# Routing tables of a mixture-of-experts kernel: two assignments side by side in place of eight

## The chip, the cores and the metric

The kernel runs on one core of a Trainium2 chip. The metric is the device time of one execution in microseconds (us); lower is better. The engines are named as the profile names them: PE is TensorE's matrix multiply, PEld its weight load, DVE is VectorE, ACT is ScalarE, POOL is GpSimd, SP is the queue that issues most DMAs. L819 is line 819 of the kernel.

## The reference, cut to what matters

```python
x = x + 0.5 * ffn(layernorm(x))
x = x + mamba(layernorm(x))
x = x + 0.5 * ffn(layernorm(x))

def ffn(x):                       # 2048 tokens of 128 numbers
    h = x + layernorm(x, g1, b1) @ attn_w.T
    t = layernorm(h, g2, b2)
    logits = t @ gate_w.T         # 8 experts
    top_vals, top_idx = top_k(logits, 2)
    rw = softmax(top_vals)
    out = sum over the two chosen experts e of rw[e] * (silu(t @ gate_proj[e].T) * (t @ up_proj[e].T)) @ down_proj[e].T
    return h + out
```

The mixture of experts (the ffn) is computed twice, with a state-space layer between. What concerns us is the routing: from `top_idx`, which rows of `t` go to which expert.

## The kernel before, in words

The 2048 tokens lie as 16 tiles (`NT`) of 128 (`P`), so there are `NA` = 32 columns of assignments (2 choices x 16 tiles), each with one assignment per partition. The experts' work is done in `STEPS` = 39 steps; a step takes 128 rows of one expert. Every assignment has a slot number, 0 to 39 x 128 - 1: its low 7 bits are the place in the step, its high bits the step. The kernel must invert this: for each slot, which token sits in it. It does so by matrix products over one-hot tables.

In each of the two passes of `ffn(r)` this happens in the following order:

- DVE computes the slot of each assignment (L1198 to L1211), and writes it as bf16 numbers into `slot_h`: row 0 the low bits, row 1 the step.
- DVE fills four tables of bf16 zeros and ones, which lie one behind another in the memory of `dtu` (so the profile calls all of them dtu): `high_hot` (L1219: is this the step of the assignment; 39 x 32 = 1248 numbers a partition), `high_of` (L1221 and L1222: the same times the lane, and times the tile's number; 1248 numbers each), and `low_hot` (L1224: is this the place; 128 x 32 = 4096 numbers, in four instructions of 1024, one per group of eight assignment columns). `counted` holds the numbers 0 to 127, each repeated, so that the comparison has a row to read; POOL writes it once a pass with the iota of L424. It lies in the memory of `c_row`.
- After each of the four L1224 the semaphore `hot_ready` rises. PE waits for it, and multiplies for each of the eight columns `low_hot[:, g, :, i]` (the stationary operand, 128 x 128) by `high_of[:, :, g, :, i]` (the moving operand, 2 x 39 = 78 columns), adding all 32 into one PSUM tile (L819).
- Meanwhile DVE works out the expert of each step (L1228 to L1232), then waits for PE (`found_ready`) and turns the sums into `dest` and `source` (L1236 to L1238). The last of these raises `plan_ready`.
- `plan_ready` releases POOL, which gathers rows (L435), ACT, which copies expert weights (L587), and PE, which begins the experts' steps (L828, L838, L849).

The order of the work is the order of the code on each engine; the waits on semaphores are written by hand. The tables are stored with the eight columns of a group innermost (`GC` = 8): the number for place n and column i of group g is at (g, n, i). So what DVE writes is contiguous, its operand `slot_h` is read in runs of eight, and one column of a table, as PE reads it, has its numbers 16 bytes apart.

Of the kernel before, what the change touches and what calls it, by code (L numbers as in the profile page):

```python
# [8 lines left out]
BF16 = mybir.dt.bfloat16  # L9
U32 = mybir.dt.uint32  # L10

P = 128
# [3 lines left out]
NG = NT // GT  # L16
# [12 lines left out]
EPS = 1e-5  # L29
TOPK = 2  # L30
NA = TOPK * NT
GC = NA // NG


RING = 4
STEPS = (TOPK * NT * P - NE) // P + NE
# [8 lines left out]
C_ROWS = 4  # L45
# [20 lines left out]
def macaron(nc, a, out):  # L66
    ctx = ExitStack()
    with ctx:
        def sb(name, shape, dt=F32):
            return ctx.enter_context(nc.sbuf_tensor(name, shape, dt))  # L70

        def sem(name):
            return ctx.enter_context(nc.semaphore(name))


        bank = ctx.enter_context(nc.psum_tensor("bank", [P, 8, 512], F32))
# [44 lines left out]
        slot_h = sb("slot_h", [P, 2, NA], BF16)  # L121
# [21 lines left out]
        dtu = sb("dtu", [P, NH, NT * P])  # L143

        hots = dtu[:].rearrange("p h n -> p (h n)").bitcast(BF16)
        low_hot = hots[:, 0:NA * P].rearrange("p (g n c) -> p g n c", g=NG, c=GC)
        high_hot = hots[:, NA * P:NA * (P + STEPS)].rearrange("p (g n c) -> p g n c", g=NG, c=GC)
        high_of = hots[:, NA * (P + STEPS):NA * (P + 3 * STEPS)].rearrange("p (a g n c) -> p a g n c", a=2, g=NG, c=GC)
        diag = dtu[:].rearrange("p h n -> p (h n)").rearrange("p (c n) -> p c n", c=NA)
        c_row = sb("c_row", [P, C_ROWS, GW])  # L150
        half_ident = c_row[:, 0, 0:P]
        counted = c_row[:, C_ROWS - 1, :].bitcast(BF16).rearrange("p (n c) -> p n c", c=GC)
        x_dbl = down_w[0:DT_ROWS].rearrange("p e i d -> p (e i d)")[:, 0:NT * P]
        bc_f = x_dbl[DR:DR + 2 * NS, :]
        dtu_turned = gate_w[:].rearrange("p e f -> p (e f)").rearrange("p (t d) -> p t d", t=NT)
# [74 lines left out]
        hot_ready = sem("hot_ready")  # L230
# [167 lines left out]
        def _(pool):  # L398
            g = nc.gpsimd
# [20 lines left out]
            def count(r):  # L420

                if r == 1:
                    pool.wait_ge(pool_read_done, len(POOL_READS))
                g.iota(counted, [[1, P], [0, GC]], base=0, channel_multiplier=0, allow_small_or_imprecise_dtypes=True)\  # L424
                    .then_inc(counted_ready, 1)

            def gather_and_scatter(r):
# [29 lines left out]
            g.iota(tile_h[:], [[P, NA]], base=-NOWHERE, channel_multiplier=0, allow_small_or_imprecise_dtypes=True)\  # L457
                .then_inc(counted_ready, 1)
            count(0)
            gather_and_scatter(0)  # L460

# [36 lines left out]
            for m in range(-3, MS):  # L498
# [4 lines left out]
                if m >= 0 and m % NS == 6 and m // NS + 2 < NG:  # L503
                    dtu_of(m // NS + 2)
            count(1)
            gather_and_scatter(1)

# [260 lines left out]
        def _(pe):  # L768
            t = nc.tensor
# [10 lines left out]
            def ffn(r):  # L780
                base = STEPS * r
                k1, k2 = FFN_LN[r][1:]
                turn_group(k1, 0)
                for g in range(NG):
                    if g + 1 < NG:
                        turn_group(k1, g + 1)
                    n = NG * r + g
# [3 lines left out]
                    for i in range(GT):  # L791
                        ins = t.matmul(bank[:, 2 + g % 2, bass.ts(i, P)], aT[:, bass.ts(GT * g + i, P)], attn_w[:],
                                       start=True, stop=True)
                    ins.then_inc(attn_ready, 1)
                turn_group(k2, 0)
                for g in range(NG):
# [3 lines left out]
                    for i in range(GT):  # L800
                        j = GT * g + i
                        ins = t.matmul(bank[:, 4 + g, bass.ts(i, NE)], tT[:, bass.ts(j, P)], router_w[:],  # L802
                                       start=True, stop=True)
                    ins.then_inc(logits_ready, 1)

                for g in range(NG):
                    pe.wait_ge(both_ready, NG * r + g + 1)
                    for j in range(GT * g, GT * (g + 1)):
                        ins = t.matmul(ranks[:, j + 1:, :], ones_h[:], both[:, j, :].unsqueeze(1).to_broadcast([P, NT - j, NE]),
                                       start=(j == 0), stop=False, skip_group_check=True)  # L810
                    ins = t.matmul(ranks[:, GT * g:GT * (g + 1), :], upper_h[:], both[:, GT * g:GT * (g + 1), :],
                                   start=False, stop=(g == NG - 1), skip_group_check=True)
                ins.then_inc(ranks_ready, 1)

                for c in range(NA):
                    g, i = c // GC, c % GC
                    if i == 0:
                        pe.wait_ge(hot_ready, NG * r + g + 1)
                    ins = t.matmul(bank[:, 7, 0:2 * STEPS], low_hot[:, g, :, i], high_of[:, :, g, :, i],  # L819
                                   start=(c == 0), stop=(c == NA - 1))  # L820
                ins.then_inc(found_ready, 1)

# [64 lines left out]
            pe.wait_ge(consts, CONSTS)  # L887
            pe.wait_ge(small_in, 16 * 3)
            ffn(0)
            for g in range(NG):  # L890
                residual(0, g)
# [74 lines left out]
            for j in range(NT):  # L966
                ins = t.transpose(bank[:, 4, bass.ts(j, 2 * NS)], bc_f[:, bass.ts(j, P)], ident[DR:DR + 2 * NS, DR:DR + 2 * NS])
# [93 lines left out]
            for m in range(MS):  # L1061
                c, j = m // NS, m % NS
# [21 lines left out]
            for h in range(NH):  # L1084
                turn_gated(NG - 1, h)
            out_project(NG - 1)
            ffn(1)
            for g in range(NG):
                residual(1, g)
# [5 lines left out]
        def _(dve):  # L1095
            v = nc.vector
# [45 lines left out]
            def ffn(r):  # L1142
                base = STEPS * r
# [66 lines left out]
                settle(v.tensor_scalar(slot_i[:, 2, :], slot_i[:, 0, :], P.bit_length() - 1, None, ALU.logical_shift_right))  # L1210
                settle(v.tensor_copy(slot_h[:], slot_i[:, 1:3, :]))  # L1211
                dve.wait_ge(counted_ready, r + 2)
                full = [P, NG, STEPS, GC]

                def of_slots(t):

                    return t.rearrange("p (g c) -> p g c", g=NG).unsqueeze(2).to_broadcast(full)

                settle(v.tensor_tensor(high_hot[:], counted[:, 0:STEPS, :].unsqueeze(1).to_broadcast(full), of_slots(slot_h[:, 1, :]),  # L1219
                                       ALU.is_equal))  # L1220
                v.tensor_scalar(high_of[:, 0], high_hot[:], lane[:, 0:1], None, ALU.mult)  # L1221
                v.tensor_tensor(high_of[:, 1], high_hot[:], of_slots(tile_h[:]), ALU.mult)  # L1222
                for g in range(NG):
                    v.tensor_tensor(low_hot[:, g], counted, slot_h[:, 0, GC * g:GC * (g + 1)].unsqueeze(1).to_broadcast([P, P, GC]),  # L1224
                                    ALU.is_equal).then_inc(hot_ready, 1)

                wide = [P, STEPS, NE]
# [53 lines left out]

            v.memset(w_dt[DR:DT_ROWS - 1, :], 0.0).then_inc(bias_row, 1)
            ffn(0)

            def measure_summed(g):
# [55 lines left out]
            for i in range(2):  # L1341
                ins = v.memset(decay_sb[i].rearrange("p (h b l) -> p h b l", h=NH, l=L)[:, :, :, 0:1], 0.0)
# [57 lines left out]
            add_x(NG - 1)  # L1400
            dve.wait_ge(x_added, NG)
            ffn(1)
            for g in range(0, NG, 2):
                dve.wait_ge(summed_ready, NG + g + 1)
# [38 lines left out]
```

## Time and profile before

| what | value |
|---|---|
| three runs, median | 592.56 us (591.93 to 594.53) |
| the profiled execution, device time | 592.17 us |
| its span, first to last instruction | 590.5 us |
| mean granted TensorE clock | 0.899 of full speed |
| busy: PE, PEld, DVE, ACT, POOL | 493.5, 441.4, 385.6, 391.6, 321.9 us |

The span is what the views of the trace cover; 1.7 us of the device time lie around it. Busy times are averages over stages with different limits, so they don't tell what a change in one stage is worth; the waits and the chain of a stage do.

### The profile page before, as it was taken

Reading aid. Unit: us, or ns where it says so; the run is one execution under the profiler, and the core shown is the slowest. Engines: PE = TensorE matmul, PEld = TensorE weight load, DVE = VectorE, ACT = ScalarE, POOL = GpSimd, SP = SyncE. Lnnn points to the kernel's source line nnn. Section 1 sums busy time; section 2 is a strip of 40 time slices with the busy share of each in tenths; the row PEclk is TensorE's granted clock in tenths of the full one; section 3 lists DMA queues with packets and bytes.
Section 4 is the critical chain, followed back from the end, with each engine's and each line's share of the span. In section 5 each row is a group of like instructions: output and inputs, shape, how many; then the busy total and the mean of one; then the engine's idle time right before and its main releaser. Section 6 shows DMA issues by size and latency. Waiting matters only on the chain.

```text
span 590.5 us, 11314 instructions
## 1 busy us (share of the span) xinstructions
PE 493.5 (84%) x3638; PEld 441.4 (75%) x3638; DVE 385.6 (65%) x823; ACT 391.6 (66%) x740; POOL 321.9 (55%) x243
## 2 busy tenths in 40 slices
PE   3656999999998946989879879886663999999997
PEld 2555999999965525777768767775563899999985
DVE  6982444444427789999998998994986344444430
ACT  3615677777507899989989888871741577777710
POOL 2004777777320005998898798793001577677630
PEclk9856999999999977779997997997665799999999
DMA  8621111112050060332343242320920111111207
GB/s 317 235 62 27 51 46 45 48 46 48 19 144 1 9 113 22 105 109 85 106 98 91 90 107 88 87 59 1 406 93 5 41 51 45 39 47 52 41 7 214
DMA packets 34154, 48.71 MB, mean 82 GB/s; under 512 B 5870, under 2 KB 22579, under 8 KB 33330
## 3 DMA queue, kind: packets, MB, share of 16 engines
q1 hardware_dynamic: 29106, 38.66, 21.8%
q0 software_dynamic: 4992, 9.32, 5.9%
q8 instruction: 32, 0.52, 0.4%
q14 instruction: 24, 0.20, 0.1%
HBM read 40.36 MB, written 8.52 MB: 83 GB/s over the span
## 4 chain that ended last, share of the span: by engine, by line
PE 55%; DVE 22%; ACT 9%; issue 6%; DMA 4%; SPq 1%; POOL 1%; DVEq 0%; POOLq 0%; ACTq 0%
PE bank L838 24%; PE bank L849 12%; DVE hid L1362 5%; PE bank L995 3%; PE bank L1027 3%; ACT up_w L718 2%; DVE stats L1114 2%; DVE aT L1362 2%; DMA x<-y_rows 2%; PE bank L1002 2%; DVE actT L1362 2%; PE bank L819 2%; PE bank L802 2%; PE bank L828 2%; DVE tT L1371 2%
## 5 line engine op out<-in xcount | busy, mean ns | idle before, releaser
L435 POOL DMA_INDIRECT rows<-t_rows,source x78 | 79.6, 1021 | 130.2 <-DVE source L1238 95.1
L1245 DVE TENSOR_TENSOR actT<-bank,sg 128x512 f32<-128x512 f32 x78 | 53.9, 691 | 116.4 <-PE bank L838 112.6
L838 PE MATMUL bank<-tT,x 128*128 128x128 f32 x832 | 105.6, 282 | 1.7 <-DVE tT L1252 1.7
L838 PEld LDWEIGHTS bank<-tT,x 128*128 128x128 f32 x832 | 100.7, 198 | 2.9 <-DVE tT L1252 2.9
L443 POOL DMA_INDIRECT y_rows<-y_row,dest x78 | 78.1, 1001 | 42.8 <-DVE y_row L1260 23.6
L718 ACT ACTIVATE up_w<-gate_w,y_row 128x256 f32<-128x256 f32 x192 | 81.2, 495 | 4.3 <-PE bank L995 4.1
L849 PE MATMUL bank<-down_w,actT 128*128 x624 | 82.6, 275 | 0.1
L995 PE MATMUL bank<-ident,up_w 128*128 128x128 f32 x384 | 56.3, 296 | 27.0 <-DVE hid L1362 9.4
L849 PEld LDWEIGHTS bank<-down_w,actT 128*128 128x128 f32 x624 | 75.8, 192 | 0.4 <-issue 0.4
L579 ACT ACTIVATE sg<-bank 128x512 f32<-128x512 f32 x78 | 46.5, 596 | 38.9 <-PE bank L838 38.9
L995 PEld LDWEIGHTS bank<-ident,up_w 128*128 128x128 f32 x384 | 48.2, 154 | 32.0 <-issue 31.0
L587 ACT ACTIVATE x<-gate_w 128x512 f32 x52 | 32.7, 630 | 44.6 <-DVE source L1238 24.9
L838 PE MATMUL bank<-tT,aT 128*128 128x128 f32 x416 | 50.7, 275 | 0.0
L838 PEld LDWEIGHTS bank<-tT,aT 128*128 128x128 f32 x416 | 48.5, 192 | 0.0
L1252 DVE TENSOR_SCALAR tT<-bank,ln_cols 128x128 f32<-128x128 f32 x78 | 31.2, 402 | 16.3 <-PE bank L828 16.3
L467 POOL TENSOR_TENSOR dtu<-dt,u 128x1024 f32<-128x1024 f32 x3 | 7.1, 2381 | 60.3 <-DVEq L1334 60.3
L481 POOL TENSOR_TENSOR x<-dtu,normed 128x1024 f32<-128x1024 f32 x16 | 37.8, 2363 | 0.0
L777 PE MATMUL bank<-ident,normed 128*128 128x128 f32 x80 | 16.9, 349 | 24.1 <-DVE normed L1138 15.9
L1027 PEld LDWEIGHTS bank<-ident,tT 128*128 128x128 f32 x224 | 26.7, 150 | 12.3 <-issue 11.2
L1027 PE MATMUL bank<-ident,tT 128*128 128x128 f32 x224 | 31.7, 292 | 0.8 <-POOL tT L491 0.8
L777 PEld LDWEIGHTS bank<-ident,normed 128*128 128x128 f32 x80 | 12.2, 183 | 26.7 <-DVE normed L1125 9.2
L587 ACT ACTIVATE x<-up_w 128x512 f32 x52 | 31.9, 613 | 0.0
(191 smaller groups left out, 1038.9 us busy)
## 6 DMA issues: line engine op xcount, KB each, us to landing
c_row<-bc_rows SPq DMA_DIRECT2D x48, 256.0 KB, 3.3
gate_w<-in_gate_w SPq DMA_DIRECT2D x2, 2048.0 KB, 8.3
up_w<-in_up_w SPq DMA_DIRECT2D x2, 2048.0 KB, 12.7
down_w<-in_down_w SPq DMA_DIRECT2D x2, 2048.0 KB, 17.2
normed<-bc_rows SPq DMA_DIRECT2D x16, 256.0 KB, 4.4
t_rows<-normed SPq DMA_DIRECT2D x2, 1024.0 KB, 6.0
normed<-y_rows SPq DMA_DIRECT2D x8, 256.0 KB, 4.4
x<-y_rows SPq DMA_DIRECT2D x8, 256.0 KB, 5.2
```

The source lines that it names most:

```text
L435: g.indirect_dma_start(out=rows[:, b, :], out_offset=None, in_=t_rows, in_offset=bass.IndirectOffsetOnAxis(ap=source[:, n:n + 1], axis=0), ...
L443: g.indirect_dma_start(out=y_rows, out_offset=bass.IndirectOffsetOnAxis(ap=dest[:, n:n + 1], axis=0), in_=y_row[:, b, :], in_offset=None, ...
L481: g.tensor_tensor(drive[k % 2].rearrange("p (h t) -> p h t", h=NH), dtu[:, :, bass.ts(c, GW)], b_row[:, k % B_ROWS, :].unsqueeze(1).to_bro ...
L579: s.activation(sg[:, m % 2, :], bank[:, m % 2, :], ACT.Silu).then_inc(silu_done, 1)
L587: s.activation(w_now[n % W_RING][:, k, :], whole[:, bass.ds(e, 1), :].rearrange("p a n -> p (a n)"), ACT.Copy).then_inc(w_ready, 1)
L718: ins = s.activation(scaled[k % 2][:, i, :], dtu_turned[:, GT * c + i, :], ACT.Copy, scale=bc_turned[:, GT * c + i, m % NS:m % NS + 1])
L838: ins = t.matmul(bank[:, 2 * k + m % 2, bass.ts(i, P)], w_now[n % W_RING][:, k, bass.ts(i, P)], tile[:, n % TILES, :], start=True, stop=True)
L849: ins = t.matmul(bank[:, 4 + m % 2, 0:D], actT[:, m % 2, bass.ts(i, P)], down_w[:, bass.ds(e, 1), i, :].rearrange("p a n -> p (a n)"), sta ...
L995: ins = t.transpose(slot_bank[m % 2][:, h, bass.ts(i, P)], scaled[k % 2][:, i, bass.ts(h, P)], ident[:])
L1027: ins = t.matmul(y_block(i, h), src[:, bass.ds(h * GW + i * P, P)], ident[:], is_transpose=True, start=False, stop=(m % NS == NS - 1), ski ...
L1245: v.tensor_tensor(actT[:, m % 2, :], bank[:, 2 + m % 2, :], sg[:, m % 2, :], ALU.mult).then_inc(mul_done, 1)
L1362: v.tensor_tensor_scan(out=state[m % STATES], data0=decays, data1=drives, initial=0.0, op0=ALU.mult, op1=ALU.add).then_inc(scan_done, 1)
```

## The change

The tables are laid out with two columns side by side (`PAIR` = 2) in place of eight: 16 pairs (`NQ`), and the number for place n and column i of pair q is at (q, n, i). The four instructions of L1224 stay four, each now over four pairs, and so do the waits of PE. `counted` holds each number twice in place of eight times, so the iota that writes it makes 256 numbers a partition in place of 1024. All other instructions are in number, order, waits and element counts what they were; those that come behind L1212 have moved down by up to four lines in the file.

```diff
-GC = NA // NG
+PAIR = 2
+NQ = NA // PAIR
...
-        low_hot = hots[:, 0:NA * P].rearrange("p (g n c) -> p g n c", g=NG, c=GC)
-        high_hot = hots[:, NA * P:NA * (P + STEPS)].rearrange("p (g n c) -> p g n c", g=NG, c=GC)
-        high_of = hots[:, NA * (P + STEPS):NA * (P + 3 * STEPS)].rearrange("p (a g n c) -> p a g n c", a=2, g=NG, c=GC)
+        low_hot = hots[:, 0:NA * P].rearrange("p (q n c) -> p q n c", q=NQ, c=PAIR)
+        high_hot = hots[:, NA * P:NA * (P + STEPS)].rearrange("p (q n c) -> p q n c", q=NQ, c=PAIR)
+        high_of = hots[:, NA * (P + STEPS):NA * (P + 3 * STEPS)].rearrange("p (a q n c) -> p a q n c", a=2, q=NQ, c=PAIR)
...
-        counted = c_row[:, C_ROWS - 1, :].bitcast(BF16).rearrange("p (n c) -> p n c", c=GC)
+        counted = c_row[:, C_ROWS - 1, 0:P * PAIR // 2].bitcast(BF16).rearrange("p (n c) -> p n c", c=PAIR)
...
-                g.iota(counted, [[1, P], [0, GC]], base=0, channel_multiplier=0, allow_small_or_imprecise_dtypes=True)\
+                g.iota(counted, [[1, P], [0, PAIR]], base=0, channel_multiplier=0, allow_small_or_imprecise_dtypes=True)\
...
                 for c in range(NA):
-                    g, i = c // GC, c % GC
-                    if i == 0:
-                        pe.wait_ge(hot_ready, NG * r + g + 1)
-                    ins = t.matmul(bank[:, 7, 0:2 * STEPS], low_hot[:, g, :, i], high_of[:, :, g, :, i],
+                    q, i = c // PAIR, c % PAIR
+                    if c % (NA // NG) == 0:
+                        pe.wait_ge(hot_ready, NG * r + c // (NA // NG) + 1)
+                    ins = t.matmul(bank[:, 7, 0:2 * STEPS], low_hot[:, q, :, i], high_of[:, :, q, :, i],
                                    start=(c == 0), stop=(c == NA - 1))
...
-                full = [P, NG, STEPS, GC]
+                full = [P, NQ, STEPS, PAIR]
...
-                    return t.rearrange("p (g c) -> p g c", g=NG).unsqueeze(2).to_broadcast(full)
+                    return t.rearrange("p (q c) -> p q c", q=NQ).unsqueeze(2).to_broadcast(full)
...
+                part = [P, NQ // NG, P, PAIR]
                 for g in range(NG):
-                    v.tensor_tensor(low_hot[:, g], counted, slot_h[:, 0, GC * g:GC * (g + 1)].unsqueeze(1).to_broadcast([P, P, GC]),
+                    now = slice(g * NA // NG, (g + 1) * NA // NG)
+                    v.tensor_tensor(low_hot[:, g * NQ // NG:(g + 1) * NQ // NG], counted.unsqueeze(1).to_broadcast(part),
+                                    slot_h[:, 0, now].rearrange("p (q c) -> p q c", c=PAIR).unsqueeze(2).to_broadcast(part),
                                     ALU.is_equal).then_inc(hot_ready, 1)
```

## Rows read from the trace of the kernel before

**Rows 1.** The page: busy us (share of the span) and instructions of each engine.

```profile
PE 493.5 (84%) x3638; PEld 441.4 (75%) x3638; DVE 385.6 (65%) x823; ACT 391.6 (66%) x740; POOL 321.9 (55%) x243
```

**Rows 2.** The chain that ended last, 35 to 60 us: start, us, what.

```profile
40.83 0.61 DVE dtu L1224
41.44 0.05 issue
41.49 4.88 PE bank L819 x32
46.39 0.21 DVE dest_f L1236
...
47.93 2.67 DMA rows<-t_rows,source
...
51.68 3.63 PE bank L838 x16
```

**Rows 3.** Timeline 24 to 58 us: start, us, engine, line, operands, [idle before <-releaser].

```profile
38.72 0.81 DVE L1219 TENSOR_TENSOR dtu<-c_row,slot_h 128x1248 bf16<-128x1248 bf16 x1
...
40.03 0.80 DVE L1222 TENSOR_TENSOR dtu<-dtu,tile_h 128x1248 bf16<-128x1248 bf16 x1
40.75 2.49 DVE L1224 TENSOR_TENSOR dtu<-c_row,slot_h 128x1024 bf16<-128x1024 bf16 x4
41.48 4.55 PEld L819 LDWEIGHTS bank<-dtu 128*128 128x128 bf16 x32 [5.73 <-DVE dtu L1224]
41.49 4.87 PE L819 MATMUL bank<-dtu 128*128 128x78 bf16 x32 [5.62 <-DVE dtu L1224]
43.16 0.47 DVE L1228 TENSOR_TENSOR past<-e_end,iota_lane 128x312 f32<-128x312 f32 x1
...
44.39 0.18 DVE L1232 CAST expert<-expert_f 128x39 int32<-128x39 f32 x1
46.39 0.20 DVE L1236 TENSOR_SCALAR dest_f<-bank 128x39 f32<-128x39 f32 x1 [1.81 <-PE bank L819]
```

**Rows 4.** Waits of the whole run: who for whom, us in total, times, longest.

```profile
DVE dest_f L1236 <- PE bank L819: 3.6, 2, 1.8
```

**Rows 5.** Line L819: nanoseconds min/median/max, first and last start, forms.

```profile
L819 PEld LDWEIGHTS bank<-dtu x64: 142/146/167, 41.5 to 453.3; 128*128 128x128 bf16 x64
L819 PE MATMUL bank<-dtu x64: 318/326/346, 41.5 to 453.5; 128*128 128x78 bf16 x64
```

**Rows 6.** Timeline 33 to 36 us, PE alone, first and last row of fourteen matmuls.

```profile
33.45 0.55 PE L809 MATMUL bank<-both,ones_h 128*128 128x128 bf16 x4
...
34.33 0.20 PE L811 MATMUL bank<-both,upper_h 128*128 128x32 bf16 x1
```

**Rows 7.** Stretches: length, busy us (count) of PE, PEld, DVE, ACT, POOL, granted clock, DMA.

```profile
33.45:34.33 0.88, 0.88 (x15) 0.88 (x16) 0.64 (x7) 0.68 (x2) 0.00 (x0) 0.50 0.00 0
41.48:46.35 4.87, 4.86 (x32) 4.53 (x32) 2.99 (x7) 0.00 (x0) 0.00 (x0) 0.50 0.00 0
51.68:55.01 3.33, 3.33 (x15) 3.33 (x16) 0.00 (x0) 1.37 (x2) 2.04 (x3) 0.50 0.15 39
...
459.12:464.56 5.44, 5.15 (x22) 4.75 (x23) 1.33 (x3) 2.31 (x4) 2.68 (x3) 0.50 0.14 36
```

**Rows 8.** DVE groups by form, whole run: shapes, count, busy us, mean ns of one.

```profile
L1245 DVE TENSOR_TENSOR actT<-bank,sg 128x512 f32<-128x512 f32 x78 | 53.9, 691 | 116.4 <-PE bank L838 112.6 <-ACT sg L579 3.8
L1371 DVE TENSOR_TENSOR tT<-hid,bank 128x1024 f32<-128x1024 f32 x6 | 7.2, 1204 | 1.1 <-PE bank L1027 1.1
...
L1224 DVE TENSOR_TENSOR dtu<-c_row,slot_h 128x1024 bf16<-128x1024 bf16 x8 | 5.0, 684 | 0.0
...
L1219 DVE TENSOR_TENSOR dtu<-c_row,slot_h 128x1248 bf16<-128x1248 bf16 x2 | 1.6, 808 | 0.1
...
L1228 DVE TENSOR_TENSOR past<-e_end,iota_lane 128x312 f32<-128x312 f32 x2 | 0.9, 473 | 0.0
...
L1198 DVE TENSOR_TENSOR over<-bank,tile_first 128x128 f32<-128x128 f32 x2 | 0.6, 292 | 0.8 <-PE bank L811 0.8
```

**Rows 9.** Line L424 on POOL: nanoseconds min/median/max, first and last start, forms.

```profile
L424 POOL IOTA c_row<- x2: 1927/1932/1937, 2.6 to 401.6; 128x1024 bf16 x2
```

## The prediction, as it was put on record

> **What bounds the kernel now.** I read the page first. PE is busy for 84% of the span, DVE for 65% [rows 1], but neither number says anything of the routing, which is short. So I turned to the chain that ended last around the change [rows 2]. It shows DVE until the first L1224 is done, then 4.88 us of PE with the 32 matmuls of L819, then DVE again at 46.39, and from there the gather (47.93) and the experts' first sixteen matmuls (51.68). The routing is thus a serial stretch in which every microsecond saved or lost moves all that comes after it, and what ends last in it is PE.
>
> The timeline [rows 3] shows what runs beside PE. The four L1224 take 2.49 us together from 40.75, so a group comes every (2.49 - 0.68) / 3 = 0.60 us. PE starts behind the first at 41.49 and is busy without a pause until 46.36. DVE has done its other work at 44.39 + 0.18 = 44.57 and then sits idle for 1.81 us until PE is done. The second pass has the same wait: 3.6 us in two times [rows 4]. This idle time is all that a faster PE can give back here: 2 x 1.82 = 3.64 us.
>
> How slow is PE for what it does? One matmul of L819 lasts 326 ns [rows 5], but they overlap; 31 pitches and the last one make 4.87 us, so the pitch is (4.87 - 0.33) / 31 = 147 ns for 78 columns. A stretch of the same phase has matmuls whose operands lie packed: L809 and L811, fourteen of them between the starts 33.45 and 34.33 [rows 6]. By the code they stream 464 + 32 + 336 + 32 + 208 = 1072 columns in 0.88 us, 0.82 ns a column, with a weight load of 128 columns for each. At that rate 78 columns take 64 ns. Both stretches have the granted clock 0.50, the level of 1.2 GHz [rows 7]. So the clock isn't the difference; L819 takes 2.3 times what packed matmuls of its width take. What differs is how its operands are read: each number 16 bytes from the last, in both the stationary and the moving one.
>
> **The change, part by part.** No engine gets another order or another wait. There are three costs.
>
> *PE.* 32 matmuls a pass now read with 4 bytes between numbers. No row of before has that step; the nearest are 147 ns (16 bytes) and 64 ns (packed), and these are the bounds. A price above 147 ns I exclude: the step gets smaller, nothing else of the matmul changes. I take 64 ns, since the old step alone makes each read land elsewhere, while now four numbers share 16 bytes.
>
> The Trainium skill ("SBUF — State Buffer", section "Door 1: The DMA port swizzle") says that the memory has lines of 16 bytes and that a reader needs at least two hits a line to run at full rate. The rows before agree: one hit a line, 147 ns. With four hits a line its rule, too, gives full rate, 64 ns by the row above.
>
> With 64 ns, eight matmuls take 0.51 us, less than the 0.60 us between groups, so PE follows DVE. The last L1224 ends at 40.75 + 2.49 = 43.24; add 0.05 us for the release [rows 2], 7 x 0.064 + 0.33 for the eight matmuls and 0.03 until DVE starts: 44.10. DVE is busy until 44.57. So DVE sets the end, L1236 starts at 44.57 in place of 46.39, and the gain is 1.82 us a pass. It stays whole while 41.49 + 31 p + 0.36 is at most 44.57, that is for a pitch p up to 88 ns.
>
> *DVE.* Six instructions a pass change their operands: L1219, L1222 and four L1224 (L1221 has one tensor, contiguous before and after, and costs what it did). The element counts stay. What they write and `counted` stay contiguous; `slot_h` and `tile_h` are read in runs of two bf16 numbers, one 4-byte word, held for 128 or 39 rounds, in place of runs of eight. Two-long runs of bf16 don't occur before, so I bound them. From below: no change, 684 and 808 ns. A gain I exclude, since the element counts are the same. From above: the rate of f32, which takes one number at a time. L1371 and L1245 give (1204 - 691) / 512 = 1.00 ns an element; L1219 against L1224 gives (808 - 684) / 224 = 0.55 ns [rows 8]. At the f32 rate an L1224 would take 1204 ns, +0.52 us, and each of the two longer ones 1204 + 224 = 1428 ns, +0.62 us: 4 x 0.52 + 2 x 0.62 = 3.32 us more a pass.
>
> I take no change. The run of two still fills a word of 4 bytes, and holding one word costs nothing in the nearest row: L1228 reads one f32 word eight times over before it goes to the next, and from L1198 to L1228 the slope is (473 - 292) / (312 - 128) = 0.98 ns an element, the same as without such an operand [rows 8]. The word is what is held in both.
>
> The Trainium skill ("Vector Engine (DVE) Microarchitecture Reference", section 5.2) speaks against this: a port runs at full rate only while its elements come in runs of at least two adjacent 4-byte words. By its figure of 0.65 cycles of 0.96 GHz for each hop this would be, as an estimate, 4 x 0.35 + 2 x 0.42 = 2.2 us more a pass, if a held word counts as a hop. L1228 disagrees, for f32. A price of this kind is rival 2 below, worked out from rows.
>
> *POOL.* The iota shrinks from 1.93 us [rows 9] to a quarter or so. It runs at 2.6 and at 401.6, long before the comparisons; the end of neither is waited for. Nothing.
>
> *What comes behind.* The gather, the weight copies and the first gate and up matmuls all wait for `plan_ready`, so all shift by the gain; the big loads and the store of `t_rows` are long done. One thing doesn't shift neatly: the clock. The experts' first matmuls run at 0.50, for 3.33 us in the first pass and 5.44 in the second, before it is granted in full [rows 7]. The same work thus had 2.1 us more of half clock in one pass than in the other, worth about 1 us. Where the rise falls after the change I can't tell; I put +-1 us of scatter on the sum and no mean.
>
> **The sum.** -2 x 1.82 = -3.64 us, PE; 0, DVE and POOL. The profiled execution would go from 592.17 to 588.5 us. It was 0.4 us under the median of its three runs; against the median of 592.56 that is 588.9.
>
> **Rivals.**
>
> 1. *DVE drops to the f32 rate with runs of two* (slower). +3.32 us a pass on DVE. DVE alone would then reach L1236 at 44.57 + 3.32 = 47.89 in place of 46.39, with PE fast and hidden: +1.50 us a pass, 595.6 us in all. It decides from 1.82 us of extra DVE time a pass, more than half of that price; below this DVE only eats the gain. For it: no row of bf16 in runs this short. Against it: L1228. Chance 0.10.
> 2. *DVE pays in part*, half the distance, 1.66 us a pass: L1236 at 46.23, a gain of 0.16 us a pass, 592.2 us. Against it: L1228 again. Chance 0.10. The Trainium skill's rule on runs of words ("Vector Engine (DVE) Microarchitecture Reference", section 5.2) leads here; with the estimate by its own figure the end would be near +0.4 us a pass, within 0.5% too.
> 3. *PE isn't helped by 4 bytes*, since any step other than packed costs the same. Pitch 147 ns, no change, 592.6 us. For it: the trace has no step between packed and 16 bytes. Chance 0.10.
> 4. *PE is helped in part*, to a pitch of 106 ns, halfway: 31 x (147 - 106) = 1.27 us a pass, 590.0 us. Chance 0.08.
> 5. *The clock.* PE will work 2.6 us in the routing in place of 4.9, but with more columns in each. If the first gate and up matmuls came to run at the full level, half of 3.33 us would go in each pass, 585.6 us; if they ran at half for 2.1 us longer in both, 591.0. Chance 0.05 together; smaller shifts are in the scatter.
>
> My forecast has the other 0.57.
>
> **How the numbers follow.** 588.9 us is the first case, 587.9 to 590.2 with its scatter. The range of 587.0 to 594.0 holds it and rivals 2 to 4 and most of 5, some 0.87; it leaves out rival 1. A measurement of this kernel can tell about 0.5%, 3.0 us, from no change, so the forecast of 3.64 us lies just past the line, at 589.6. Of the forecast's 0.57 I give 0.43 to faster and 0.14 to the same, of rival 5 0.03, of rival 4 0.02: 0.48 faster. Slower is rival 1 with a little of rival 2: 0.13. The rest, 0.39, is the same.
>
> **What the profile will show.** If right: L1224 still near 684 ns and L1219 near 808; the 32 matmuls spread over about 2.6 us, with PE waiting for DVE between groups; L1236 without a wait for PE, 5.85 us behind the start of L1219 in place of 7.67; and gates, weights and gather 1.8 us earlier in each pass. DVE is then what bounds the routing. If L1224 is above 1.1 us, rival 1 holds. If L1236 still waits and the span of the matmuls is 4.9 us, rival 3. Wrong in another way would be a stretch behind `plan_ready` that doesn't shift with it; then the clock or the gather took the gain.

## The result, and the profile after

The changed kernel took 589.35 us in the median of six runs (588.0 to 592.89), the kernel before in the same comparison 593.6 us (591.93 to 595.83). The ratio of after to before is 0.9934, with an interval of [0.9909, 0.996]: by the ratio 3.9 us faster, 2.4 to 5.4; the two medians lie 4.25 us apart.

The chain of the kernel after, around the routing (start, us, what), answers to [rows 2]. L1220 is the old L1219, L1227 the old L1224, L820 the old L819, L1232 and L1236 the old L1228 and L1232, L1240 to L1242 the old L1236 to L1238:

```profile
38.64 0.82 DVE dtu L1220
...
40.74 2.40 DVE dtu L1227 x4
43.15 0.40 DVE past L1232
...
44.31 0.18 DVE expert L1236
44.49 0.11 DVE dest_f L1240
```

The 4.88 us of PE are gone from it: DVE now runs from the first table to the plan with gaps of 0.03 us at most. The timeline of the kernel after, 35 to 60 us, answers to [rows 3]:

```profile
38.64 0.81 DVE L1220 TENSOR_TENSOR dtu<-c_row,slot_h 128x1248 bf16<-128x1248 bf16 x1
...
40.66 2.49 DVE L1227 TENSOR_TENSOR dtu<-c_row,slot_h 128x1024 bf16<-128x1024 bf16 x4
41.40 2.33 PEld L820 LDWEIGHTS bank<-dtu 128*128 128x128 bf16 x32 [5.72 <-DVE dtu L1227]
41.40 2.51 PE L820 MATMUL bank<-dtu 128*128 128x78 bf16 x32 [5.62 <-DVE dtu L1227]
...
44.31 0.18 DVE L1236 CAST expert<-expert_f 128x39 int32<-128x39 f32 x1
44.40 0.19 DVE L1240 TENSOR_SCALAR dest_f<-bank 128x39 f32<-128x39 f32 x1
...
44.86 0.18 DVE L1242 TENSOR_SCALAR source<-dest 128x39 uint32<-128x39 uint32 x1
```

PE ends at 43.91 in place of 46.36, and L1240 has no idle time ahead of it, where the old L1236 had 1.81 us. From the start of the first high table to the start of the last instruction of the plan it is 44.86 - 38.64 = 6.22 us; before it was 8.14 (38.72 to 46.86). The second pass has 8.14 (446.16 to 454.30) and 6.22 as well:

```profile
446.07 0.81 DVE L1220 TENSOR_TENSOR dtu<-c_row,slot_h 128x1248 bf16<-128x1248 bf16 x1
...
452.29 0.18 DVE L1242 TENSOR_SCALAR source<-dest 128x39 uint32<-128x39 uint32 x1
```

So the routing gave 2 x 1.92 = 3.84 us.

The groups of DVE and PE, over the whole run, answer to [rows 5] and [rows 8]. First DVE's groups by form (mean ns of one behind the busy time):

```profile
L1227 DVE TENSOR_TENSOR dtu<-c_row,slot_h 128x1024 bf16<-128x1024 bf16 x8 | 5.0, 684 | 0.0
L1220 DVE TENSOR_TENSOR dtu<-c_row,slot_h 128x1248 bf16<-128x1248 bf16 x2 | 1.6, 808 | 0.1
```

Then line L820 (ns min/median/max):

```profile
L820 PEld LDWEIGHTS bank<-dtu x64: 102/143/145, 41.4 to 451.0; 128*128 128x128 bf16 x64
L820 PE MATMUL bank<-dtu x64: 245/263/266, 41.4 to 451.1; 128*128 128x78 bf16 x64
```

DVE's tables cost what they did before, to the nanosecond. The matmul's own duration fell from 326 to 263 ns, and its mean pitch (from start to start), as DVE paces it, from 147 to (2.51 - 0.26) / 31 = 73 ns. The 2.51 us are three times the 0.60 us from one table group to the next, then seven pitches and a last matmul of 0.26: within a group of eight the pitch is (2.51 - 1.81 - 0.26) / 7 = 63 ns. Stretches of the kernel after (length, busy us of PE, PEld, DVE, ACT, POOL, granted clock, DMA), against [rows 7]:

```profile
49.70:52.88 3.18, 3.18 (x15) 3.18 (x16) 0.00 (x0) 1.36 (x2) 2.02 (x3) 0.50 0.18 41
52.88:56.00 3.12, 2.83 (x20) 2.43 (x20) 1.32 (x3) 1.68 (x3) 1.23 (x2) 0.76 0.08 21
457.07:460.73 3.66, 3.66 (x18) 3.66 (x18) 0.00 (x0) 1.21 (x2) 2.00 (x2) 0.52 0.21 54
```

The experts' first matmuls still run at the half clock, the level of 1.2 GHz: in the first pass for 3.18 us and, by the mean of 0.76, about half of the next 3.12, some 1.3 us longer than before; in the second for 3.5 us, nearly two shorter. And the routing's matmuls stay at it:

```profile
41.40:43.91 2.51, 2.51 (x32) 2.08 (x32) 2.48 (x5) 0.00 (x0) 0.00 (x0) 0.50 0.00 0
```

One thing in this profile doesn't fit a gain of 3.84 us: its span is only 2.7 us shorter, and the second routing begins at 446.07, where before it began at 446.16. What the first pass had gained had gone by then. That had to be looked at.

### The profile page after: what moved, and what is told of

It reads as the page before. It is cut to its first block, busy times and chain, and to the rows that moved or that the text cites. A ratio compares the mean times of both kernels' runs of the same rounds, so it can differ in the third digit from the quotient of the medians.

```text
span 587.8 us, 11314 instructions
## 1 busy us (share of the span) xinstructions
PE 493.0 (84%) x3638; PEld 441.2 (75%) x3638; DVE 385.4 (66%) x823; ACT 391.9 (67%) x740; POOL 321.1 (55%) x243
## 4 chain that ended last, share of the span: by engine, by line
PE 54%; DVE 25%; ACT 7%; issue 6%; DMA 4%; POOL 2%; SPq 0%; DVEq 0%; POOLq 0%; ACTq 0%
PE bank L839 24%; PE bank L850 12%; DVE hid L1366 4%; PE bank L996 3%; DVE stats L1115 2%; DVE actT L1366 2%; PE bank L1028 2%; PE bank L1003 2%; DMA x<-y_rows 2%; DVE aT L1366 2%; ACT up_w L719 2%; PE bank L884 2%; PE bank L803 2%; PE bank L1047 2%; PE bank L829 2%
## 5 line engine op out<-in xcount | busy, mean ns | idle before, releaser
L996 PE MATMUL bank<-ident,up_w 128*128 128x128 f32 x384 | 58.2, 303 | 24.7 <-DVE hid L1366 7.1
L996 PEld LDWEIGHTS bank<-ident,up_w 128*128 128x128 f32 x384 | 50.0, 158 | 29.2 <-issue 29.0
L1028 PEld LDWEIGHTS bank<-ident,tT 128*128 128x128 f32 x224 | 29.5, 161 | 12.7 <-issue 11.6
L1028 PE MATMUL bank<-ident,tT 128*128 128x128 f32 x224 | 34.8, 310 | 0.8 <-POOL tT L492 0.8
```

The lines of the kernel that those rows point to most:

```text
L996: ins = t.transpose(slot_bank[m % 2][:, h, bass.ts(i, P)], scaled[k % 2][:, i, bass.ts(h, P)], ident[:])
L1028: ins = t.matmul(y_block(i, h), src[:, bass.ds(h * GW + i * P, P)], ident[:], is_transpose=True, start=False, stop=(m % NS == NS - 1), ski ...
```

## The experiments

A kernel in which the two tables have layouts of their own served for most of them. Its difference to the changed kernel, with `LC` columns side by side in `low_hot` (stationary) and `HC` in `high_of` (moving), and a second iota for the high table's row of numbers:

```diff
-PAIR = 2
+LC = 8
+HC = 2
...
+                g.iota(counted_steps, [[1, STEPS], [0, HC]], base=0, channel_multiplier=0, allow_small_or_imprecise_dtypes=True)\
+                    .then_inc(counted_ready, 1)
...
-                    ins = t.matmul(bank[:, 7, 0:2 * STEPS], low_hot[:, q, :, i], high_of[:, :, q, :, i],
+                    ins = t.matmul(bank[:, 7, 0:2 * STEPS], low_hot[:, c // LC, :, c % LC], high_of[:, :, c // HC, :, c % HC],
```

**Which operand's read was slow.** First, pairs in the moving table alone (`LC` = 8, `HC` = 2).

> The table of the moving operand (high_of) has pairs, that of the stationary one (low_hot) stays in eights; a second short iota gives each table its own row of numbers. Theory A, the moving read is what was slow: the pitch of the 32 matmuls falls from 147 ns to about 65, they are spread over 2.6 us, and DVE no longer waits at dest_f. Theory B, the stationary read is what was slow: pitch 147 ns and a wait of 1.8 us at dest_f in each pass, as before. Theory C, both reads count and the slower sets the pace: 147 ns or little less. DVE's two high tables near 808 ns, the four low ones 684 ns in every theory.

Then the reverse (`LC` = 2, `HC` = 8).

> The reverse: low_hot in pairs, high_of in eights. Theory A: pitch 147 ns, wait 1.8 us a pass. Theory B: about 65 ns, no wait. Theory C: 147 ns or little less.

Timeline of the first, then of the second:

```profile
38.69 0.81 DVE L1223 TENSOR_TENSOR dtu<-c_row,slot_h 128x1248 bf16<-128x1248 bf16 x1
...
41.45 2.55 PE L823 MATMUL bank<-dtu 128*128 128x78 bf16 x32 [5.62 <-DVE dtu L1231]
...
44.46 0.19 DVE L1244 TENSOR_SCALAR dest_f<-bank 128x39 f32<-128x39 f32 x1
...
44.91 0.18 DVE L1246 TENSOR_SCALAR source<-dest 128x39 uint32<-128x39 uint32 x1
```

```profile
41.34 4.67 PE L823 MATMUL bank<-dtu 128*128 128x78 bf16 x32 [5.63 <-DVE dtu L1231]
...
46.05 0.20 DVE L1244 TENSOR_SCALAR dest_f<-bank 128x39 f32<-128x39 f32 x1 [1.62 <-PE bank L823]
```

With pairs for the moving operand alone, the routing takes 6.22 us (38.69 to 44.91), all of the gain. With pairs for the stationary one alone it takes 7.94 us; the pitch is (4.67 - 0.32) / 31 = 140 ns, some 7 ns less than before. Theory A holds. The stationary operand's 16 bytes cost about as little beside a fast moving read: with pairs in the moving table alone the pitch within a group is (2.55 - 1.81 - 0.27) / 7 = 67 ns, beside 63 with pairs in both. Times were 589.0 and 594.1 us, one run each beside 590.9 for the kernel before, which alone would tell little.

**How the pitch goes with the step.** Four columns side by side in both tables (`LC` = `HC` = 4), 8 bytes from number to number.

> Both tables with four columns side by side, 8 bytes from number to number. If what counts is that at least two numbers lie in 16 bytes: pitch about 65 ns behind DVE's 75 ns of delivery, no wait, as with pairs. If the cost grows with the step: between 65 and 147 ns, near 106, and a wait at dest_f of some 0.6 us a pass. The rival of runs on DVE: no difference here to runs of two or eight, 684 and 808 ns.

It took 6.23 us a pass, with no wait at dest_f, and 2.61 us for the 32 matmuls; the single run took 587.8 us. That is (2.61 - 0.26) / 31 = 76 ns, too near to the 75 at which DVE delivers to tell who sets it. Two kernels in which PE waits for all four groups can; their difference to the one above:

```diff
-                    if c % (NA // NG) == 0:
-                        pe.wait_ge(hot_ready, NG * r + c // (NA // NG) + 1)
+                    if c == 0:
+                        pe.wait_ge(hot_ready, NG * (r + 1))
```

> Pairs in both tables, but TensorE waits for all four low tables before its first matmul, so that DVE doesn't pace it. This shows the real pitch at 4 bytes: 63 to 65 ns, 32 matmuls in 31 x 0.064 + 0.26 = 2.25 us. They begin 1.8 us later, near 43.3, and end near 45.5, later than DVE's 44.5, so dest_f waits about 1.1 us again and the routing takes 7.3 us a pass. If the first matmuls of a group hid a slower read: a pitch above 70 ns.

> The same with four columns side by side, 8 bytes. If two numbers in 16 bytes are enough for the full rate: 64 ns and 2.25 us, as with pairs. If the cost grows with the step: 75 ns or more and 2.6 us or more. The kernel with quads that starts early couldn't tell, as its 2.61 us are near DVE's own pace.

Timeline of the late kernel with pairs, then of that with fours:

```profile
43.26 2.26 PE L823 MATMUL bank<-dtu 128*128 128x78 bf16 x32 [7.43 <-DVE dtu L1231]
...
45.56 0.20 DVE L1244 TENSOR_SCALAR dest_f<-bank 128x39 f32<-128x39 f32 x1 [1.01 <-PE bank L823]
```

```profile
43.31 2.62 PE L823 MATMUL bank<-dtu 128*128 128x78 bf16 x32 [7.43 <-DVE dtu L1231]
...
45.96 0.20 DVE L1244 TENSOR_SCALAR dest_f<-bank 128x39 f32<-128x39 f32 x1 [1.36 <-PE bank L823]
```

Pairs: (2.26 - 0.26) / 31 = 64 ns, the rate of the packed matmuls. Fours: (2.62 - 0.26) / 31 = 76 ns, so this was PE's own pitch in the early kernel too. So 8 bytes in both operands aren't quite free, and neither pure theory holds for them, but the cost is 12 ns of the 83 that 16 bytes in both add. When PE starts this late it is again what the plan waits for, by 1.0 us a pass with pairs and 1.4 with fours; the routing takes 7.34 and 7.69 us. The gain of the change needs both a fast PE and an early start. The single runs took 590.8 and 593.2 us, beside 592.05 for the kernel before.

To the other side, all 32 columns side by side in the moving table, pairs in the stationary one (`LC` = 2, `HC` = 32): 64 bytes.

> low_hot in pairs, high_of with all 32 columns side by side, 64 bytes from number to number. If a moving read pays once for each number that lies in a line of its own, however far the next: pitch 140 ns as with 16 bytes (the kernel with pairs for the stationary table alone), 4.67 us for the 32. If the cost grows with the step: above 160 ns and above 5.3 us.

Timeline:

```profile
41.39 4.44 PE L823 MATMUL bank<-dtu 128*128 128x78 bf16 x32 [5.62 <-DVE dtu L1231]
...
45.87 0.20 DVE L1244 TENSOR_SCALAR dest_f<-bank 128x39 f32<-128x39 f32 x1 [1.39 <-PE bank L823]
```

(4.44 - 0.31) / 31 = 133 ns, even 7 ns less than with 16 bytes in the moving table. The routing takes 7.71 us; the single run took 591.0 us, beside 593.1 for the kernel before. From 16 bytes on the cost doesn't grow with the step. The Trainium skill's statement on lines of 16 bytes in "SBUF — State Buffer", which the prediction weighed, fits this: every number in a line of its own is slow, and 64 bytes are no worse than 16. Where it says that two hits are enough for full rate, 76 against 64 ns shows a small rest.

**What DVE would have cost.** Each column by itself (`LC` = `HC` = 1).

> Both tables with each column by itself: packed reads for TensorE, and DVE reads one number of slot_h again and again, in runs of one. This prices the rival that DVE drops to the f32 rate: the low tables 684 to about 1204 ns each, the high ones 808 to about 1430, +3.3 us a pass on DVE, dest_f then 1.4 us later than before the change and about 3.3 later than with pairs, with no wait for TensorE. If DVE holds its rate even so: 684 and 808 ns and times as with pairs. Pitch of TensorE within a group, which DVE doesn't pace here: 64 ns if packed reads are like those with 4 bytes.

DVE's groups, and PE's first two groups on the timeline:

```profile
L1231 DVE TENSOR_TENSOR dtu<-c_row,slot_h 128x1024 bf16<-128x1024 bf16 x8 | 9.2, 1216 | 0.0
L1223 DVE TENSOR_TENSOR dtu<-c_row,slot_h 128x1248 bf16<-128x1248 bf16 x2 | 2.9, 1458 | 0.1
```

```profile
43.29 0.70 PE L823 MATMUL bank<-dtu 128*128 128x78 bf16 x8 [7.45 <-DVE dtu L1231]
44.42 0.70 PE L823 MATMUL bank<-dtu 128*128 128x78 bf16 x8 [0.44 <-DVE dtu L1231]
```

1216 and 1458 ns, against 1204 and 1428 worked out. The routing took 9.66 us, 3.44 more than with pairs, and the run 598.1 us. So the rival's price was right, but it is paid at runs of one and not at runs of two. PE, which waits for DVE in each group, has a pitch of (0.70 - 0.26) / 7 = 63 ns with packed reads: 4 bytes cost no more than that.

**Where the first pass's gain had gone.** The kernel before and the changed one, once more each, unedited.

> The kernel before, once more, for the scatter of the stages around the routing. Main theory: from the start of the first high table to the last instruction of the plan 8.14 us in both passes, as in the first profile to 0.02, while the experts' steps, the state-space layer and the tail differ by up to 1, 3 and 1 us from profile to profile of whatever kernel. Rival, that the changed kernel really loses in the state-space layer what it gained in the first pass (the stage took 273.9 us before and 275.4 after): this one should show 273.9 again to within 0.3.

> The changed kernel, once more, with five rounds. Main theory: 2 x 1.92 us less than before and nothing else, a ratio of 0.9935 plus or minus 0.0025; its routing takes 6.22 us a pass. Rival, a loss in the layer between: ratio 0.996 to 1 and a layer of 275.4 us again.

> The changed kernel beside it, on the same chip and against the same runs of the kernel before: ratio 0.9935 plus or minus 0.0025, and 1.5 us above the kernel with both things moved if that gain lasts to the end.

Worked out from the timelines, in us: the routing (first high table to the last instruction of the plan) of each pass; the experts of pass one (from there to the first bn_stats on PSUM); the state-space layer and the beginning of pass two (to its first high table); and the tail (from the plan to the end).

| kernel | routing 1 | experts | layer | routing 2 | tail | span |
|---|---|---|---|---|---|---|
| before | 8.14 | 125.4 | 273.9 | 8.14 | 136.2 | 590.5 |
| before, again | 8.13 | 126.3 | 275.2 | 8.13 | 136.2 | 592.5 |
| changed | 6.22 | 125.8 | 275.4 | 6.22 | 135.5 | 587.8 |
| changed, again | 6.23 | 125.7 | 275.7 | 6.23 | 136.1 | 588.6 |
| changed, third | 6.22 | 125.8 | 273.7 | 6.22 | 137.1 | 587.6 |
| moving pairs | 6.22 | 125.8 | 274.4 | 6.23 | 136.0 | 587.3 |
| fours | 6.23 | 125.4 | 273.5 | 6.23 | 136.0 | 586.0 |

The layer takes 273.5 to 275.7 us whichever of these kernels it is (276.5 with pairs in the stationary table alone), the experts differ by 0.9 and the tail by 1.6. The routing repeats to 0.01 us. The loss in the first pair of profiles was scatter: the kernel before gave 275.2 us for the layer the second time, and the changed one 273.7 the third. What makes the layer vary was not looked into. Two more comparisons over the whole time gave ratios of 0.9932 [0.9901, 0.9964] and 0.9939 [0.992, 0.9959]; 3.84 us of 593.3 is 0.9935.

**What bounds the routing now.** If it is DVE, work taken off DVE must shorten it.

```diff
+                eng.wait_ge(steps_ready, r + 1)
+                s.activation(high_of[:, 0].rearrange("p q n c -> p (q n c)"), high_hot[:].rearrange("p q n c -> p (q n c)"),
+                             ACT.Copy, scale=lane[:, 0:1]).then_inc(lanes_ready, 1)
...
-                v.tensor_scalar(high_of[:, 0], high_hot[:], lane[:, 0:1], None, ALU.mult)
...
-                settle(v.tensor_scalar(expert_f[:], expert_f[:], float(NE - 1), None, ALU.min))
-                v.tensor_copy(expert[:], expert_f[:])
...
                 v.tensor_scalar(source[:], dest[:], NT * P - 1, None, ALU.bitwise_and).then_inc(plan_ready, 1)
+                settle(v.tensor_scalar(expert_f[:], expert_f[:], float(NE - 1), None, ALU.min))
+                v.tensor_copy(expert[:], expert_f[:]).then_inc(expert_ready, 1)
```

> From the changed kernel, two things taken off DVE's path, which now sets the end of the routing: ScalarE writes the half of high_of that holds the lanes (one ACTIVATE of 1248 numbers, beside DVE's own table), and the last two instructions on the experts' numbers come behind the plan, with a semaphore of their own for ScalarE and TensorE. If DVE is what bounds: first minus 0.46 us, then minus 0.3 us, together the routing takes 5.4 to 5.5 us a pass in place of 6.22, and 1.5 us in all come off, ratio to the kernel before 0.991. If TensorE's matmuls bound, or ScalarE's table is late: 6.2 us a pass and the ratio of the changed kernel. ScalarE should need about 1.2 us for its table, a little more than DVE needs until the first low table.

What the cut leaves out are waits: PE's first matmul also waits for ScalarE's half of the table, and ScalarE's weight copies and PE's second turn of rows wait for the experts' numbers.

Timeline of its first pass, 36 to 46 us (from a second profile of it):

```profile
38.76 0.81 DVE L1229 TENSOR_TENSOR dtu<-c_row,slot_h 128x1248 bf16<-128x1248 bf16 x1
39.60 1.33 ACT L579 ACTIVATE dtu<-dtu,lane 128x1248 bf16<-128x1248 bf16 x1 [4.21 <-DVE dtu L1229]
39.60 0.81 DVE L1232 TENSOR_TENSOR dtu<-dtu,tile_h 128x1248 bf16<-128x1248 bf16 x1
40.33 2.49 DVE L1236 TENSOR_TENSOR dtu<-c_row,slot_h 128x1024 bf16<-128x1024 bf16 x4
41.13 2.27 PEld L828 LDWEIGHTS bank<-dtu 128*128 128x128 bf16 x32 [5.33 <-ACT dtu L579]
...
43.76 0.20 DVE L1246 TENSOR_SCALAR dest_f<-bank 128x39 f32<-128x39 f32 x1
...
44.22 0.18 DVE L1248 TENSOR_SCALAR source<-dest 128x39 uint32<-128x39 uint32 x1
```

44.22 - 38.76 = 5.46 us a pass, 0.76 less, as expected: DVE is the bound. (The weight copies, which wait for the experts' numbers, start only 0.46 us earlier than in the changed kernel.) The time was less clear. The ratio was 0.9922 [0.9892, 0.9951], hardly under the changed kernel's 0.9932 in the same comparison (medians 588.56 and 588.48 us), and its layer took 278.8 us in the profile, more than any other. So it was run again beside the changed kernel.

> The kernel with both things off DVE's path, once more. Its routing is 0.75 us a pass shorter than the changed kernel's, but its layer between took 278.8 us in the one profile, against 273.4 to 276.5 in the others. If that was scatter: 273.4 to 276.5 here, and 1.5 us less than the changed kernel in the same call. If the gain is given back later: 278 us or more again, and no difference.

The layer of the same kernel now took 273.4 us, so the 278.8 doesn't belong to the kernel; the ratio was 0.9893 [0.9869, 0.9918], 586.5 us in the median, beside 0.9939 for the changed kernel. Both comparisons put it clear of the kernel before. Against the changed kernel it is 1.5 us ahead by the routing in its trace, 0.6 and 2.7 us by the two comparisons; in the first of them the intervals overlap for the most part, so only the second shows the gain in the whole time.

## Why the prediction was right

- *PE's term.* It said a pitch of 64 ns for the bare matmul, with DVE setting the pace in the kernel, 0.60 us for eight; the bare pitch is 64, and the mean one 73. The cause, too, was the one named, the step between numbers, but the prediction didn't know which operand mattered. It is the moving one; the stationary one is worth 4 to 7 ns. Its limit for the whole gain, a pitch up to 88 ns, fits the fours, which at 76 lost none of it.
- *DVE's term.* It said no change at runs of two, with f32 rate as the upper bound. 684 and 808 ns as before. The nearest row, an f32 word held for eight elements, pointed the right way, but it could only show that holding a word costs nothing at the f32 rate; that 16-bit numbers keep their faster rate in runs of two was in part a guess, and the loss of that rate at runs of one shows that it might have failed. The rule on runs of words in the Trainium skill ("Vector Engine (DVE) Microarchitecture Reference", section 5.2) did not hold here for a word that is held: the runs show no extra time, where the estimate by its figure was 2.2 us a pass.
- *The limit of the gain.* It said 1.82 us a pass, DVE's idle time; measured 1.92. The missing 0.1 us is the first instruction behind the wait: before, it started when PE was done, and now it starts at 44.40, while L1236, the last instruction before the wait (44.31 + 0.18), is still running. An idle time in front of a wait is not all that its removal gives back.
- *The sum.* -3.64 us forecast, -3.84 by the traces, -3.9 measured. The 588.9 us forecast stands against 589.35 measured, beside a kernel before that was 1 us slower in those runs than in the first three. (With +-1 us of scatter, 588.9 gives 587.9 to 589.9, not 590.2; nothing hangs on it.)
- *The rivals.* DVE at the f32 rate: not at runs of two; real at runs of one. DVE in part, PE not helped, PE helped in part: none occurred. The clock: it stayed at 0.50 in the routing and through the experts' first fifteen matmuls, and the start of the full level moved both ways. That it scatters is seen in the same stretch of one kernel, first the kernel before again (0.66 the first time), then the changed one again (0.77 the first time; the granted clock is the third number from the end):

```profile
53.00:56.00 3.00, 2.94 (x14) 2.53 (x13) 0.24 (x1) 0.96 (x2) 1.00 (x1) 0.50 0.17 44
```

```profile
53.00:56.00 3.00, 2.60 (x22) 2.37 (x22) 1.32 (x3) 1.75 (x3) 1.39 (x2) 0.98 0.07 22
```

- *POOL.* Nothing, as said, but for the wrong size: the iota fell to 1.51 us, not to a quarter of 1.93. It is hidden in both.

## What to carry to other kernels

When many small matmuls run slower than their columns, look at the bytes between neighbouring numbers of the moving operand: up to 4 bytes it was free here, and at 16 the matmul took 2.2 times as long (140 against 64 ns). Here the layout to choose is one that is packed enough for PE and still gives DVE runs of two 16-bit numbers; both ends of that choice cost microseconds, the middle costs nothing. And when a change moves a serial stage by less than the scatter of the others, compare that stage alone: it repeated to 0.01 us, while six executions of each kernel could place the gain in the whole run only between 2.4 and 5.4 us.

## What the runs showed that I had not expected

The iota on POOL is not paid by its elements. With 128 numbers each repeated eight, four, two times and once (1024, 512, 256 and 128 elements of bf16) it took 1.93, 1.19, 1.5 (1.51 to 1.53) and 1.08 us (1.35 in the second pass): halving the elements from 512 to 256 made it longer. Spans on POOL are rough, but this one is in both passes of each kernel. And a moving read with 64 bytes between numbers was a little faster than one with 16, 133 against 140 ns, with the same stationary table.
